# Attention stage of a four-layer graph network: one step works on a different pair of tiles on each engine, instead of four pairs going through phase by phase

### What is the reference?

```python
s_n = (s - mean(s)) * rsqrt(var(s) + EPS)           # per node row
v_n = v / sqrt(mean(sum(v * v)) + EPS)
msg_s = (s_n @ Ws_src)[src] + (s_n @ Ws_dst)[dst]   # per edge
msg_v = (v_n x Wv_src)[src] + (v_n x Wv_dst)[dst]
w1 = rbf @ W_rbf
m1_s, m1_v = _cg_tp(msg_s, msg_v, y0, y1, w1...)    # elementwise products with the edge's factors y
a = leaky_relu(m1_s @ W_alpha) . alpha_dot          # logits
val_s = m1_s @ Ws_val; val_v = m1_v x Wv_val
val_v = val_v * sigmoid(val_s @ Wg); val_s = sigmoid(val_s)
m2_s, m2_v = _cg_tp(val_s, val_v, y0, y1, w2...)
h = [m2_s @ Ws_vlin, m2_v x Wv_vlin]                # weighted by the softmax of a in the next stage
```

### Which lines change?

A function `slots` walks over all pairs in steps. In one step each engine does its list of tasks, each for another pair: the number beside a task says how many pairs ahead of (or behind) the step's own pair it works. TensorE's and VectorE's orders of work are those of the lists below. All PSUM buffers except the one of the radial weights are single: banks 0 and 1 are shared by the three kinds of transposes (one bank for each tile of a pair), bank 2 holds messages, banks 3 and 4 weights, bank 5 values, banks 6 and 7 the last products. The two copies out of banks 0 and 1 are now made per tile. The scalar part is no longer normalised by VectorE: GpSimd multiplies by the factor, and the mean is taken out by centring the weights `src_m` and `dst_m` once, with a matmul and a subtraction each while weights are loaded. GpSimd makes the norm's factors per pair. The last combination reads the edge factors from a second small tile (`late`, 6 values per edge), loaded by its own DMA.

```diff
+    def slots(eng, *tasks):
+            def group(i):
+                for b in range(PLACES):
+                    for task, off in tasks:
+                        at, place = pair(i, b, off)
+                        if there(at):
+                            task(at, place)
+            for i in (-2, -1, 0, 1):
+                group(i)
+            with eng.Fori(2, iters - 2) as i:
+                group(i)
+            for i in (iters - 2, iters - 1, iters):
+                group(i)
...
-        b_t = tuple(banks[:, k:k + 2, :].rearrange("p a e -> p (a e)") for k in (0, 2))
-        b_m, b_w = (halves[4], halves[5]), (halves[6], halves[7])
-        b_u = (banks[:, 0:2, :], banks[:, 2:4, :])
-        b_vt = banks[:, 4, :], banks[:, 0, :]
-        b_h = (banks[:, 2:4, :], banks[:, 4:6, :])
+        b_t, b_m, b_w, b_va, b_h = (banks[:, 0, :], banks[:, 1, :]), halves[2], (halves[3], halves[4]), halves[5], banks[:, 6:8, :]
...
+                slots(sp, (row_loads, 5), (attr_loads, 3), (edge_loads, 1), (late_loads, -2), (stores, -4))
...
-                    pool.tensor_scalar(ves[:, 0, :, :], mvs[:, :, :, 1], EPS, None, ALU.add).then_inc(ve_done, 1)
-                    for r in range(2):
-                        pool.tensor_tensor(rss[:, r, :, :], ves[:, r, :, :], w["half"][:, :, :], ALU.pow).then_inc(scl, 1)
+                    pool.tensor_scalar(ve[b][:, 0, :], mv[b][:, :, 1], EPS, None, ALU.add).then_inc(ve_done[b], 1)
+                    pool.tensor_scalar(ve[b][:, 1, :], ss[b][:, :], EPS, None, ALU.add).then_inc(ve_done[b], 1)
+                    pool.tensor_tensor(rs[b][:, :, :], ve[b][:, :, :], w["half"][:, 0:2, :], ALU.pow).then_inc(scl[b], 1)
+                def normalise(i, b):
+                    for k in range(2 * K):
+                        to = xn[b][:, k, 0:CS] if k < K else xn[b][:, k - K, XN - CS:XN]
+                        ins = pool.tensor_scalar(to, xr[b][:, k, 0:CS], rs[b][:, 0, k:k + 1], None, ALU.mult)
+                slots(pool, (factors, 3), (normalise, 3), (gathers, 5))
...
-                def normalise(i, b):
-                    dve.wait_ge(scl, 2 * i + 2)
-                    for k in range(2 * K):
-                        ins = dve.tensor_scalar(to, xr[b][:, k, 0:CS], mvs[:, b, k, 0:1],
-                                                rss[:, 0, b, k:k + 1], ALU.subtract, ALU.mult)
+                slots(dve, (products, 0), (messages, -3), (values, -1), (statistics, 4))
...
+                slots(act, (last_products, -3), (gates, -1), (values_out, -2), (products_out, 0), (normalise, 3),
+                      (messages_out, 1), (rows_out, 2), (squared, 4))
...
+                def turn_rows(i, b):
+                    pe.wait_ge(xn_s[b], i + 1)
+                    pe.wait_ge(xn_v[b], i + 1)
+                    before = pair(i, b, -2)[0]
+                    for n, k in enumerate(ORDER):            # ORDER = (1, 0)
+                        if there(before):
+                            behind(pe, m1_out, i, b, -2, 2, K - 1 - n)
...
+                def messages(i, b):
+                    pe.wait_ge(turned_out[b], 2 * i + 2)
+                    pe.wait_ge(attr_in[b], 16 * i + 16)
+                    behind(pe, msg_out, i, b, -1)
+                    behind(pe, m1_ready, i, b, -2)
...
+                def turn_products(i, b):
+                    pe.wait_ge(m1_ready[b], i + 1)
+                    behind(pe, turned_out, i, b, 1, 2)
+                    for n, k in enumerate(ORDER):
+                        if n:
+                            behind(pe, v_out, i, b, -2)
...
+                def values(i, b):
+                    pe.wait_ge(m1_out[b], 2 * i + 2)
+                    behind(pe, acts, i, b, -1)
+                    behind(pe, c_a, i, b, -1)
...
+                def turn_values(i, b):
+                    pe.wait_ge(c_ready[b], i + 1)
+                    behind(pe, turned_out, i, b, 3, 2)
...
+                def last_products(i, b):
+                    pe.wait_ge(v_out[b], i + 1)
+                    behind(pe, d_b, i, b, -1)
+                    behind(pe, e_out, i, b, -1)
...
+                slots(pe, (last_products, -3), (values, -1), (turn_values, -2), (turn_products, 0), (messages, 1), (turn_rows, 2))
```

More of the change, by code:

```diff
@@ L482, in load_weights @@
         pw = A.ps("pw", [W96, 512])
+        share, averages = A.sb("share", [P, P]), [A.ps(f"averages{k}", [P, 512]) for k in range(2)]
         zeroed, ident_done, weights_in = A.sem("zeroed"), A.sem("ident_done"), A.sem("weights_in")
-        scaled, products, slots_set = A.sem("scaled"), A.sem("products"), A.sem("slots_set")
+        scaled, products, slots_set, averaged = A.sem("scaled"), A.sem("products"), A.sem("slots_set"), A.sem("averaged")
         slots_out = A.sem("slots_out")
@@ L520, in _ @@
                 dve.memset(half[:, :, :], -0.5)
+                dve.memset(share[:, :], 1.0 / CS)
                 dve.memset(eps[:, 0:1], EPS)
@@ L533, in _ @@
                 dve.tensor_copy(ends_r[CV:CV + 1, 0:CS], pw[0:1, 128:128 + CS]).then_inc(scaled, 1)
-                dve.wait_ge(scaled, len(scales) + len(colscales) + 2)
+                dve.wait_ge(averaged, 1)
+                for k, t in enumerate((w["src_m"], dst_m)):
+                    block_ = slice(CS * k, CS * k + CS)
+                    dve.tensor_tensor(t[block_, 0:CS], t[block_, 0:CS], averages[k][block_, 0:CS], ALU.subtract).then_inc(scaled, 1)
+                dve.wait_ge(scaled, len(scales) + len(colscales) + 4)
             @block.tensor
@@ L543, in _ @@
                 pe.matmul(pw[0:1, 128:192], cols[0:64, 9:10], raw_dst[:, :], start=False, stop=True).then_inc(products, 1)
+                pe.wait_ge(scaled, len(scales) + len(colscales))
+                for k, t in enumerate((w["src_m"], dst_m)):
+                    block_ = slice(CS * k, CS * k + CS)
+                    ins = pe.matmul(averages[k][:, 0:CS], share[block_, :], t[block_, 0:CS], start=True, stop=True)
+                ins.then_inc(averaged, 1)
     return w
@@ L1398, in attend0 @@
     K = PAIR
+    ORDER = (1, 0)
+    assert iters > 5 and K == len(ORDER)
     with phase(nc) as ctx:
@@ L1444, in pos, with pair, there, behind @@
             return (PLACES * i + b) * K * P
+        def pair(i, b, off):
+            more, place = divmod(b + off, PLACES)
+            return i + more, place
+        def there(i):
+            return not isinstance(i, int) or 0 <= i < iters
+        def slots(eng, *tasks):
[11 more added lines that the diff above has]
+                group(i)
+        def behind(eng, sems, i, b, off, per=1, less=0):
+            at, place = pair(i, b, off)
+            if there(at):
+                eng.wait_ge(sems[place], per * at + per - less)
         with nc.Block() as block:
@@ L1460, in edge_loads @@
[L1460 to L1471, removed]
@@ L1473, in _, with row_loads @@
-                sp.wait_ge(cleared, 1)
[L1474 to L1483, removed]
+                def row_loads(i, b):
+                    free(sp, xn_s[b], i)
+                    free(sp, xn_v[b], i)
+                    at = pos(i, b)
+                    sp.dma_start(xr[b][:, 0:K, :], tiles_of(d["B0"], at, K)).then_inc(in_[b], 16)
+                    sp.dma_start(eint[b][:, :, :], tiles_of(d["eint"], at, K)).then_inc(in_[b], 16)
@@ new lines, in attr_loads, with edge_loads, late_loads @@
+                def attr_loads(i, b):
+                    free(sp, msg_done[b], i)
+                    sp.dma_start(attr[b][0:16, :], d["attr16"][0:16, bass.ds(pos(i, b), K * P)]).then_inc(attr_in[b], 16)
+                def edge_loads(i, b):
+                    free(sp, c_ready[b], i)
+                    sp.dma_start(meta[b][:, :, :], tiles_of(d["meta"], pos(i, b), K)).then_inc(meta_in[b], 16)
+                def late_loads(i, b):
+                    free(sp, h_ready[b], i)
+                    sp.dma_start(late[b][:, :, :], tiles_of(d["meta"], pos(i, b), K)[:, :, M_Y:M_Y + 6]).then_inc(late_in[b], 16)
@@ L1505, in body @@
[L1505 to L1515, removed]
@@ L1517, in _, with gathers @@
-                body(0)
-                with pool.Fori(1, iters) as i:
-                    body(i)
+                def gathers(i, b):
+                    free(pool, d0_out[b], 16 * i)
+                    apart(pool, in_[b], 32 * i + 32, passed)
+                    for k in range(K):
+                        pool.indirect_dma_start(
+                            xr[b][:, K + k, :], None, d["xa"],
+                            bass.IndirectOffsetOnAxis(ap=eint[b][:, k, 3:4], axis=0),
+                            bounds_check=top, oob_is_err=False).then_inc(d_in[b], 16)
@@ new lines, in normalise @@
+                def normalise(i, b):
+                    free(pool, turned[b], 2 * i)
+                    apart(pool, scl[b], i + 1, passed)
+                    for k in range(2 * K):
+                        to = xn[b][:, k, 0:CS] if k < K else xn[b][:, k - K, XN - CS:XN]
```

(189 more changed lines are left out.)

225 lines of the change are left out of this document (52 added, 173 removed).

### What does the profiler show before the change?

The page is one execution under the profiler, slowest core; times in us unless marked ns, Lnnn a source line. Parts: engine busy times, 40 slices in busy tenths (PEclk is TensorE's granted clock), DMA queues, the critical chain, the costliest instruction groups (busy, mean ns, idle before and its releaser), DMA issues. The chain is left out here.

```text
span 6885.6 us, 138297 instructions
## 1 busy us (share of the span) xinstructions
PE 5421.9 (79%) x35130; PEld 4876.1 (71%) x35130; DVE 4731.8 (69%) x18553; ACT 2993.0 (43%) x8711; POOL 2932.5 (43%) x4175
## 2 busy tenths in 40 slices
PE   2999999999877667777776454888887888868786
PEld 1888888888655466666665454777776777767776
DVE  2666666666555566766666897787876888767776
ACT  0666666666555544444443122333322333324333
POOL 0566667776433332222221133333323333347776
PEclk9999999999999878887887676999998999989998
DMA  1333222222388711222121465333333333323333
GB/s 51 72 80 81 80 77 77 77 77 77 82 155 156 152 50 49 56 54 51 49 53 48 105 147 138 75 79 79 80 69 78 81 80 81 78 69 84 86 91 66
DMA packets 1128150, 562.67 MB, mean 82 GB/s; under 512 B 477613, under 2 KB 1117435, under 8 KB 1127966
## 3 DMA queue, kind: packets, MB, share of 16 engines
q1 hardware_dynamic: 1025188, 487.23, 29.7%
q0 software_dynamic: 75680, 58.03, 4.7%
q10 hardware_dynamic: 27200, 16.49, 0.8%
HBM read 370.58 MB, written 235.84 MB: 88 GB/s over the span
## 5 line engine op out<-in xcount | busy, mean ns | idle before, releaser
L1016 PE MATMUL nodes_b_y<-cw_mid,nodes_tm 128*128 128x320 f32 x2352 | 829.0, 434 | 0.3
L929 ACT ACTIVATE nodes_tm<-nodes_b_t 128x384 f32<-128x384 f32 x1176 | 575.0, 489 | 514.3 <-PE nodes_b_t L1002 472.7
L2231 POOL DMA_INDIRECT l_xs<-D,l_slot x600 | 627.7, 1046 | 278.0 <-issue 230.0
L1017 PEld LDWEIGHTS nodes_b_y<-cw_head,nodes_tm 128*128 128x128 f32 x2352 | 447.2, 190 | 186.0 <-issue 0.4
L889 DVE SCALAR_TENSOR_TENSOR nodes_u<-nodes_b_y,nodes_xin 128x160 f32<-128x160 f32 x784 | 265.4, 380 | 379.3 <-PE nodes_b_y L1018 379.3
L1017 PE MATMUL nodes_b_y<-cw_head,nodes_tm 128*128 128x160 f32 x2352 | 511.7, 299 | 0.0
L1018 PE MATMUL nodes_b_y<-cw_tail,nodes_tm 128*128 128x160 f32 x2352 | 511.5, 299 | 0.0
L1511 POOL DMA_INDIRECT att_xr<-in_xa,att_eint x200 | 209.8, 1049 | 630.3 <-DMA att_attr<-attr 581.9
L2030 POOL TENSOR_SCALAR l_n_ve<-l_n_mv 128x4 f32<-128x4 f32 x150 | 35.3, 235 | 1029.8 <-DVE l_n_mv L2021 1022.4
L2440 ACT ACTIVATE l_we<-l_bank 128x384 f32<-128x384 f32 x200 | 98.0, 490 | 826.7 <-PE l_bank L2500 826.7
L889 DVE SCALAR_TENSOR_TENSOR nodes_u<-nodes_b_y,nodes_xin,nodes_u 128x160 f32<-128x160 f32 x784 | 265.4, 380 | 222.3 <-PE nodes_b_y L1018 222.3
(11 more groups left out here) (436 smaller groups left out, 17880.8 us busy)
## 6 DMA issues: line engine op xcount, KB each, us to landing
nodes_xin<-in_xa SPq DMA_DIRECT2D x392, 161.0 KB
out_x<-nodes_res SPq DMA_DIRECT2D x392, 160.0 KB, 1.8
l_xd<-D SPq DMA_DIRECT2D x300, 163.0 KB, 2.6
B<-sources_x SPq DMA_DIRECT2D x300, 160.0 KB, 5.3
l_xs<-B SPq DMA_DIRECT2D x300, 160.0 KB
l_row<-dst_row SPq DMA_DIRECT2D x300, 128.5 KB, 3.1
D<-l_xo SPq DMA_DIRECT2D x200, 163.0 KB
D<-upd_x SPq DMA_DIRECT2D x100, 163.0 KB, 3.8
```

What stands on the lines that cost most here:

```text
L929: act.activation(tm[b][:, :], b_t[b % SLOTS][:, 0:3 * P], ACT.Copy).then_inc(turned_out[b], 1)
L1016: pe.matmul(b_y[s], tm[b][:, 2 * P:3 * P], mid[l][:, :], start=True, stop=False)
L1017: pe.matmul(b_y[s][:, 0:C], tm[b][:, 0:P], head[l][:, :], start=False, stop=False)
L2231: pool.indirect_dma_start(xs[b][:, k, :], None, d[f"D{l}"], bass.IndirectOffsetOnAxis(ap=slot[b][:, k:k + 1], axis=0), bounds_check=top, o ...
```

### How long did it take before?

| | |
|---|---|
| Profiled execution | 6887.11 us |
| Its span in the trace | 6885.6 us |
| Mean granted TensorE clock, whole span | 0.909 |
| Busy, whole span | PE 79%, DVE 69%, ACT 43%, POOL 43% |
| First row load of the stage (L1456) | at 2399.4 us |
| Last store of `h` (L1470) | at 3761.9 us |
| One gather on POOL (L1511, x200) | 1049 ns, two for a pair |
| The page's digits for PE, slices 15 to 22 of 40 | 7 7 7 6 4 5 4 8 |

### What was predicted before the run?

Phase changes, not a full engine, were taken to bound the attention stage; 99 x (13.0 - 10.4) = 257 us off, plus about 15 us at the start, small costs aside, gave 6620 us, 8 times in 10 between 6520 and 6740.

### What happened to the run time?

New time over old: 0.9363, so faster.

The kernel after takes 6443.33 us (median of 4 runs, 6440.65 to 6450.5) against 6888.11 us for the one before: a ratio of 0.9363, 95% interval 0.9345 to 0.938, or 445 us less. That is faster than the whole forecast range of 6520 to 6740 us.

What follows compares the result with a forecast made beforehand.

Steps and rivals of the forecast that it cites:

- The mechanism: Attention stage: giving each engine another pair's work removes VectorE's idle time at phase changes, 103.8 + 65.5 + 55.1 us in 900 us.
- 8.3 us a pair: VectorE in the attention stage: 9.3 us a pair, less about 1.0 us for four normalisations moved away.
- The earlier end of the first pair: Start of the attention stage: the first pair no longer waits for three others, about 15 us off.
- 5 to 6 us: GpSimd's estimated work per pair with the normalisations, two gathers and the power, below the other engines.
- The feared lock of in-order queues over single banks: TensorE and ScalarE queues lock into a loop with VectorE, over 13.3 us a pair, about 6960 us; slower given 0.04.
- 9.8 us a pair: TensorE's busy time per pair in the attention stage's steady part at clock 0.84, expected to stay the fullest.
- 0.6 us of waits: TensorE's new waits from single banks and transposes sharing banks 0 and 1, most lying under other products.
- 10.4 us: Expected time per pair in the attention stage instead of 13.0 us, worth 257 us over 99 intervals.
- less if denser work raises its clock: TensorE's 9.8 us a pair might fall if its clock rose above 0.84; no size was given.

### Why was the prediction right in its direction and wrong in its size?

**The main cause.** The kernel went from 6888 to 6443 us, 445 us less, practically all of it in the attention stage (1362.5 to 916.6 us), because giving each engine another pair's work in every step removed the idle time that VectorE and TensorE had between phases, until the limit was VectorE's own work: 8.17 us busy in a step of 8.66 us, where a pair had taken 12.98 us. Three kernels with the same steps show that VectorE is the limit. With the normalisation's four operations (0.23 to 0.24 us each) back on VectorE the step was 0.93 us longer (9.59 us). With the last combination cut from nine operations on VectorE to two and a small copy, so that `h` lacks several of its terms, it was 0.97 us shorter (7.69 us). With the first product of the values made twice on TensorE it was no longer (8.59 us).

**How the 4.32 us a pair divide.** With the steps but the normalisation left on VectorE a pair took 9.59 us, so the steps, with all that came with them (single banks, copies per tile, factors per pair, the second small tile), are worth 3.39 us and the move to GpSimd 0.93 us on top. The move alone, in the old phases, gave 0.73 us a pair, and 65 us of the kernel's time. Within the 3.39 us the clock has a part: the old phases with 80 useless transposes a round, and so a clock of 0.97 instead of 0.84, took 12.16 us a pair, 0.82 us less. The remaining 2.6 us are what the runs leave for the waits between phases; this is a difference of runs, the two parts may overlap, and no run took apart what came with the steps.

**What held.** The mechanism was forecast: VectorE's waits at the beginning of each phase vanish (103.8 + 65.5 + 55.1 = 224 us in 900 us of the old trace, 5 us in 600 us of the new one behind ScalarE). VectorE was forecast at 8.3 us a pair and came to 8.17. The earlier end of the first pair was forecast to save 15 us and saved 18.3. GpSimd was forecast at 5 to 6 us and came to 6.7 us (four multiplications in 2.1 us, a power of 128x8 in 1.77 us), below VectorE and TensorE as forecast, though above ScalarE's 6.3 us. The feared lock of in-order queues over single banks did not come: shared banks and all, TensorE reached 98.6% busy once VectorE had less to do.

**The step that failed.** The forecast took TensorE as the fullest engine, at 9.8 us a pair, allowed 0.6 us of waits over it and came to 10.4 us. The allowance has about the right size, for the step is 0.5 us above the fullest engine. That is partly luck: it was meant for TensorE's waits, and in the run where TensorE was the fullest, the step was only 0.1 us above its work (7.69 and 7.58 us). The 9.8 us were wrong. They were 294.46 us busy of 400 us, times 13.3 us, in a stretch with a granted clock of 0.84, and part of that busy time was half clock. The floor of the same work, measured in the steps with VectorE's last combination cut short, is 394.32 / 400 x 7.69 = 7.58 us at a clock of 1.00. In the change TensorE was busy 7.67 us a step. So it lay below VectorE and not above it. The step came to 8.66 us where 10.4 us were forecast, and 99 x 1.74 = 172 us of the 177 us by which the forecast was off are this one term. The forecast said "less if denser work raises its clock" and gave that no price, though the stretch had what an estimate needs: 9.8 x 0.84 = 8.2 us, already level with VectorE's 8.3. With 8.2 to 8.3 us and the same 0.6 us of waits the sum is 99 x (13.0 - 8.9) + 15 = 421 us, 6467 us in all, 24 us from the measured time.

The trace of the old phases with 80 useless transposes a round shows how much the clock takes of the way from 9.8 to 7.6 us. The whole of TensorE from 2700 to 3600 us, and the row of those transposes:

```profile
2700.00:3600.00 900.00, 750.96 (x5622) 696.40 (x5622) 663.24 (x2816) 459.58 (x1592) 267.40 (x217) 0.97 0.23 56
...
L1749 PE MATMUL att_banks<-w_ident 128*128 128x128 f32 x1440 | 197.2, 276 | 4.4 <-ACT att_m1t L1694 4.4
```

In the 72 pairs of that window the transposes take between 158 us (1440, started 0.11 us apart) and 197.2 us (their own row, which overlaps with its neighbours). That leaves 7.7 to 8.2 us a pair for TensorE's own work, in the old phases at a clock of 0.97. So most of the gap was the clock. What is left down to 7.6 us I put down to the tails of products that stand alone before a wait and count as busy; that was not tested.

The Trainium skill's "Perfetto Trace Analysis", in "Identifying the Most-Contended Engine", says that a matmul's busy time is no good measure of how near TensorE is to its limit, and would have the work done against the peak, and the busy time of weight loads, used instead. Here the weight loads would have helped only in part: weight loads were busy 268.43 of 400 us before, 8.9 us a pair, and 364.09 of 400 us, 7.0 us a pair, where TensorE was full. They are stretched by a low clock as well: those of the values' vector products took 258 ns each in the kernel before and 195 ns in the old phases with 80 transposes.

**Where the clock fell.** The old trace shows it inside one round. Four stretches of 4 us (columns as in the other rows of stretches: PE, PEld, DVE, ACT, POOL, clock):

```profile
3036.00:3040.00 4.00, 3.75 (x33) 3.75 (x33) 1.82 (x13) 1.71 (x5) 2.25 (x3) 1.00 0.33 62
3040.00:3044.00 4.00, 2.18 (x14) 2.10 (x14) 3.33 (x27) 1.73 (x11) 0.33 (x1) 0.86 0.14 43
3044.00:3048.00 4.00, 4.00 (x19) 4.00 (x19) 2.10 (x9) 1.22 (x8) 0.00 (x0) 0.50 0.04 11
3048.00:3052.00 4.00, 4.00 (x19) 3.64 (x18) 2.05 (x8) 2.04 (x14) 0.00 (x0) 0.50 0.23 70
```

and the two sides of the fall in the order of time (start us, us, what [idle before]):

```profile
3038.99 0.52 PE L1798 MATMUL att_banks<-w_va_m,att_m1t 128*128 128x160 f32 x2
...
3042.86 0.87 PE L1798 MATMUL att_banks<-w_va_m,att_m1t 128*128 128x160 f32 x2 [1.82 <-DVE att_la L1603]
```

The clock is at its upper level, 2.4 GHz, until TensorE has waited 1.82 us for VectorE; then it is at 1.2 GHz, and the same two instructions take 0.87 us instead of 0.52 us, with fewer instructions in a stretch that reads 100% busy (19 against 33). So this wait was paid twice, as the wait and as slow products behind it, which were values and the transposes of values, on the way to VectorE's next work. Not every wait did this: in the same round TensorE waited 2.22 us for VectorE before the products at 3026.09 us, and the clock stayed at 1.00 from 3020 to 3040 us. What decides between the two stays open here. "TensorE: Matmul & The Clock Gate" of the Trainium skill, in "HAM oscillation — how this bites in real kernels", describes a kernel whose products start slow again after each wait, there a wait for transfers; the trace agrees for some of the waits on another engine, as the one above, with a mean clock of 0.84 in the old steady part and 0.97 in the new.

### What carries over to other kernels?

Read an engine's own work at the clock that it will have, not at the one that it had: busy time in a stretch with a clock of 0.84 and pauses gave TensorE 9.8 us where its floor was 7.6 us, and turned the order of the two fullest engines round. When phases of four pairs are turned into steps of different pairs, the step comes to the fullest engine's work plus a small allowance (here 8.17 + 0.5 us, and 7.58 + 0.1 us where TensorE was the fullest), even with single banks. The lists of this kernel put a pair's next task on another engine in the same step or in the next one; no run tried other distances. Once one engine is full, only its own operations count: 0.93 us put on it cost 0.93 us a step, and a doubled product on another, 0.25 us more busy time a step at a higher clock, cost nothing.

### What did the hardware show that was not expected?

Useless work on TensorE made the old kernel faster: 80 transposes of the identity a round took the clock from 2600 to 3000 us from 0.84 to 0.97 and the kernel from 6866.88 to 6786.27 us. In the new steps a doubled product took the clock from 0.97 to 1.00; whether the kernel got faster by it isn't shown, for the ratios to before, 0.9363 and 0.9348, have intervals that overlap (0.9345 to 0.938 and 0.9332 to 0.9363). "TensorE: Matmul & The Clock Gate" of the Trainium skill says, in "Part 4: PE-mode transpose", that transposes do not count toward a raised clock as products do; here the clock rose when nothing but transposes was added, so the measurement decides against it for these f32 transposes among products.

GpSimd's power is not in proportion to its elements: 1769 ns for 128x8 against 2913 ns for 128x16, so making the factors per pair costs 1.77 us where a quarter of a round's two powers was 1.46 us.
